# Third of six graph layers: the linear bias times the sum of weights, added to the context in PSUM by VectorE in place of a bias product on TensorE

## What was changed

In the stage that is not closing, the bias product is left out and the linear product starts its PSUM bank itself. VectorE then adds bias times sum of weights (the bank's column D) to the context in PSUM ahead of its statistics, and the statistics wait for that write. The bias row comes once, spread over all partitions, into the first slot of the gain tile, which is loaded during the second stage.

```diff
@@ products (TensorE) of exp_gnn
             pe.wait_ge(S("h_lo"), T("h_lo", K, c - 1))
-            core.bias_product(pe, bH[:, 0:D], bias)
+            if closing:
+                core.bias_product(pe, bH[:, 0:D], bias)
             for kt in range(KT):
                 last = mm3(pe, bH[:, 0:D], [xh[:, kt], xl[:, kt]], [w[:, kt] for w in weights[2]],
-                           False, kt == KT - 1)
+                           kt == 0 and not closing, kt == KT - 1)
@@ ctx_stats (VectorE) of exp_gnn
             dve.wait_ge(S("ctx"), T("ctx", K, c - 2))
-            dve.bn_stats(col(c, ST, 6), bC[c % 2][:, 0:D]).then_inc(S("bn"), 1)
+            context = bC[c % 2]
+            if not closing:
+                if isinstance(K, int) and K == 0 and c == 2:
+                    dve.wait_ge(core.sem("bias_e"), 16)
+                dve.scalar_tensor_tensor(context[:, 0:D], core.gain[:, 0], context[:, D:D + 1], context[:, 0:D],
+                                         op0=ALU.mult, op1=ALU.add).then_inc(S("biased"), 1)
+                dve.wait_ge(S("biased"), T("biased", K, c - 2))
+            dve.bn_stats(col(c, ST, 6), context[:, 0:D]).then_inc(S("bn"), 1)
@@ sync of attention (second stage)
             core.load_weights(sp, n + 1)
+            sp.wait_ge(*prev.every("shifted"))
+            sp.dma_start(core.gain[:, 0], core.bias_in[5].unsqueeze(0).to_broadcast([128, D])).then_inc(core.sem("bias_e"), 16)
```

## What the kernel has to compute

```python
u = u_left * adj_tri + u_left * diag_mask + u_right * swapaxes(adj_tri, 1, 2)
delta_exp_u = exp(u) * adj
attention = delta_exp_u / (sum(delta_exp_u, axis=2, keepdims=True) + 1e-10)
h_lin = einsum('bsh,oh->bso', h, W_lin[l]) + b_lin[l]
ctx = matmul(attention, h_lin)
h = relu(_layer_norm(ctx, ln_a[l], ln_b[l]))      # sigma with ddof=1, eps=1e-3
```

## Baseline

| | before |
|---|---|
| time, median of 3 runs (us) | 2865.74 (2863.84 to 2865.77) |
| the profiled execution's own time (us) | 2861.34 |
| its span (us) | 2859.6 |
| TensorE matmul, busy share of the span | 98% |
| TensorE weight load | 93% |
| VectorE | 81% |
| ScalarE | 58% |
| GpSimd | 73% |
| 1200 to 1300 us (third stage): TensorE, VectorE, ScalarE, GpSimd busy us of 100 | 100.00, 72.71, 45.85, 76.58 |
| 1700 to 1800 us (fourth stage): the same | 100.00, 84.79, 54.56, 87.82 |

### Profiler output for the unedited kernel

One profiled execution on the slowest core, in us unless ns is written; L12 is line 12 of the kernel. 1 busy time (PEld: TensorE's weight loads), 2 busy tenths in 40 slices (PEclk: granted clock), 3 DMA queues, 4 the chain that ended last, 5 costly groups with the idle time before them and its releaser, 6 DMA issues. The chain is left out here.

```text
span 2859.6 us, 74581 instructions
## 1 busy us (share of the span) xinstructions
PE 2803.2 (98%) x20096; PEld 2671.0 (93%) x20096; DVE 2306.5 (81%) x8607; ACT 1668.8 (58%) x4603; POOL 2093.5 (73%) x3054
## 2 busy tenths in 40 slices
PE   7999998999999999999999999999999999999997
PEld 7999997999999998999999999998999999999997
DVE  6888886899999996777777888887777777888887
ACT  4655555888888885444444555554544445555554
POOL 5877775777676776777777888887766667777776
PEclk9999999999999999999999999999999999999998
DMA  6434343333333334333334444444222223333432
GB/s 157 95 93 95 93 96 71 98 81 73 79 73 79 73 77 105 77 82 79 81 78 128 109 107 109 110 105 100 66 66 67 66 64 81 94 95 94 95 94 70
DMA packets 821654, 254.22 MB, mean 89 GB/s; under 512 B 670090, under 2 KB 819364, under 8 KB 821412
## 3 DMA queue, kind: packets, MB, share of 16 engines
q1 hardware_dynamic: 821540, 252.87, 37.2%
HBM read 177.18 MB, written 79.69 MB: 90 GB/s over the span
## 5 line engine op out<-in xcount | busy, mean ns | idle before, releaser
L419 PE MATMUL bank<-even_hi 128*128 128x384 f32 (+1 forms) x1152 | 421.2, 366 | 17.3 <-POOL even_lo L654 16.1
L420 PE MATMUL bank<-even_lo,even_hi 128*128 128x384 f32 (+1 forms) x1152 | 411.2, 357 | 0.0
L421 PE MATMUL bank<-even_hi,even_lo 128*128 128x384 f32 (+1 forms) x1152 | 411.0, 357 | 0.0
L1434 POOL TENSOR_TENSOR e_attn<-e_attn,hs_attn 128x384 f32<-128x384 f32 x256 | 204.0, 828 | 134.0 <-DVE hs_attn L1463 134.0
L1372 ACT ACTIVATE e_attn<-a_attn,hs_attn 128x128 f32<-128x128 f32 x768 | 297.5, 395 | 0.6 <-DVE hs_attn L1474 0.6
L419 PEld LDWEIGHTS bank<-even_hi 128*128 128x128 f32 x1152 | 217.2, 189 | 40.9 <-issue 16.0
L421 PEld LDWEIGHTS bank<-even_hi,even_lo 128*128 128x128 f32 x1152 | 217.0, 188 | 16.8
L420 PEld LDWEIGHTS bank<-even_lo,even_hi 128*128 128x128 f32 x1152 | 217.4, 189 | 5.4
L419 PE MATMUL bank<-last_hi 128*128 128x384 f32 (+1 forms) x576 | 209.8, 364 | 0.0
L420 PE MATMUL bank<-last_lo,last_hi 128*128 128x384 f32 (+1 forms) x576 | 204.9, 356 | 0.0
L421 PE MATMUL bank<-last_hi,last_lo 128*128 128x384 f32 (+1 forms) x576 | 204.6, 355 | 0.0
(11 more groups left out here) (249 smaller groups left out, 10928.9 us busy)
## 6 DMA issues: line engine op xcount, KB each, us to landing
x<-scratch SPq DMA_DIRECT2D x1280, 48.0 KB, 2.3
scratch<-o SPq DMA_DIRECT2D x192, 192.0 KB, 2.3
res<-scratch SPq DMA_DIRECT2D x192, 192.0 KB, 2.4
adj<-adj SPq DMA_DIRECT2D x384, 64.0 KB, 2.0
scratch<-y SPq DMA_DIRECT2D x128, 192.0 KB, 1.9
x<-x SPq DMA_DIRECT2D x256, 48.0 KB, 2.3
res<-x SPq DMA_DIRECT2D x64, 192.0 KB, 2.4
out<-o SPq DMA_DIRECT2D x64, 192.0 KB, 1.9
```

Of the source, the lines that this page charges most:

```text
L419: pe.matmul(out, lhs[0], rhs[0], start=first, stop=False)
L420: pe.matmul(out, lhs[0], rhs[1], start=False, stop=False)
L421: return pe.matmul(out, lhs[1], rhs[0], start=False, stop=last)
L1434: pool.tensor_tensor(ee, ee, m[:, RK, part].unsqueeze(2).to_broadcast([128, KT, N]), ALU.mult)\
```

## A guess before measuring

TensorE sets the third stage's pace, but the pass lengthens each pair's loop 0.6 us against 0.2 us slack: the 11 us saved vanish, 0.4 us a pair, about 12 us, is lost; 2877 us, range 2860 to 2884.

## Measured

Slower: a run takes 0.59% more time than it did.

| | before | after |
|---|---|---|
| median of 4 runs (us) | 2864.79 (2862.21 to 2865.77) | 2881.09 (2879.28 to 2883.92) |
| ratio, with its 95% interval | | 1.0059 (1.0042 to 1.0077) |
| span of the profiled execution (us) | 2859.6 | 2877.6 |
| 1300 to 1400 us (third stage): TensorE, VectorE, ScalarE, GpSimd busy us of 100 | 100.00, 72.51, 45.48, 74.68 | 96.65, 75.88, 43.41, 72.38 |

The account below looks back on a forecast made before the run.

Parts of the forecast that it names:

- the gain on TensorE is 0.17 us a product: Third stage, TensorE: a bias product's successor starts 0.17 us later, so leaving out 64 gives back 11 us if nothing else stops TensorE.
- the gain would vanish in TensorE's wait: TensorE waits ahead of the context product, and the 0.35 us saved per pair of graphs is lost in that wait.
- the pass in even steps lies in the chain: In even steps VectorE's added pass lengthens the slackless chain from the last pair product to eT_lo by 0.6 us.
- the pass in odd steps falls into waits: In odd steps VectorE's added pass should fall into its waits for GpSimd.
- 0.6 us of pass against 0.2 us of slack: Loop of each pair of graphs: 0.4 us more lost ahead of the context product, about 12 us for 32 pairs.
- the strongest way to the other side: GpSimd's work is reordered in time, eT_lo keeps its lead, TensorE never waits: 2855 us; chance of faster 0.15.

## Looking back

### Why the prediction was right, and where its sum was too small

The prediction was 2877 us, slower; 2881.09 us were measured. The cause of the loss: in the third stage a chain through four engines closes on itself once for each pair of graphs. The last pair product on TensorE lets VectorE make its residue and then the context's statistics; GpSimd makes the deviation, VectorE the factors, ScalarE the normalized t, GpSimd the gain, the shift, two masks and the low half of the transposed weights, and TensorE's next context product waits for that. Without the pass this chain takes 12.98 us a pair, and TensorE's own work took 13.12 us. VectorE's pass in even steps lies in the chain with 0.66 us and makes it 13.64 us. 32 x (13.64 - 13.12) is 16.6 us; 16.3 us were measured (2864.79 to 2881.09 us). Part of this closeness is luck: three pairs near the stage's start lose 1.36 us each, and the stage's last pair takes 1.9 us less than before.

- That the gain on TensorE is 0.17 us a product and not its busy 0.34 us: right as a spacing of starts. The Trainium skill says in "Perfetto Trace Analysis", section "Identifying the Most-Contended Engine", that the share of time in matmuls is a poor measure of TensorE's distance from its roofline; the trace agrees, with 0.34 us busy against 0.17 us of spacing.
- That the gain would vanish in TensorE's wait: right. With the bias products put back beside the pass the time of a pair stayed at 13.64 us and the kernel took 2881.42 us.
- That the pass in even steps lies in the chain: right. With passes in even steps alone the time of a pair was 13.64 us as well (2877.35 us). And when GpSimd made the deviation twice in even steps of the kernel before, which lengthens the chain by 0.52 us with TensorE's and VectorE's work unchanged, a pair took 13.48 us and the kernel 2875.04 us.
- That the pass in odd steps falls into waits: right for nearly all pairs. With passes in odd steps alone, and the bias products of the odd graphs left out, the kernel took 2860.66 us, against 2863.81 us before on the same chip. It failed in three pairs near the stage's start, in which VectorE also splits the next weights: passes in odd steps alone took these from 13.28 to 13.93 us each.
- That 0.6 us of pass against 0.2 us of slack lose 0.4 us a pair, 12 us in all and 2877 us: the terms were mis-sized. The pass moves the statistics by 0.66 us (0.62 us of its own and the wait for its write), and only 0.14 us of room count, the difference between TensorE's 13.12 us and the chain's 12.98 us. What the room lacks is mostly TensorE's restart, for which the sum had no term: after a wait the second context matmul starts 0.28 us after the first, without one 0.18 us (medians). The context product followed GpSimd's low half by 0.36 us before and by 0.09 us where it waits (medians), which is 0.27 us of room; less 0.10 us for the restart it is 0.17 us, an estimate. 0.66 - 0.14 is the measured 0.52 us.
- That the strongest way to the other side was 2855 us, all 11 us kept: too much. With neither pass nor bias product the kernel still took 2859.17 us, since the chain's 12.98 us stand in place of TensorE's shorter work. About 32 x 0.14 = 4.5 us were to be had from the bias products in this stage.

The Trainium skill, "VectorE: DVE Perf Modes", section "The TRN2 errata — SBUF-src ops pay a fixed extra latency per instruction", has 120 cycles and the columns divided by the acceleration for PSUM to SBUF, at 0.96 GHz. An estimate from it for the pass, which writes back to PSUM, with an acceleration of one: 504 cycles, 0.525 us. The trace has a median of 0.619 us, so the measurement decides.

### What to carry to other kernels

A TensorE without gaps can be the limit by a small margin: here it was 0.14 us in 13.12 us. Before work is taken from it, follow the chain that returns to it (the last product, what is made of it, the next product that waits for the result) through every engine and compare its length with TensorE's time for one turn: as long as the chain stays as it is, the difference is all that can be won. Work put on an engine with idle time is free only where the chain doesn't pass and the engine has the idle time in that very step. In most pairs the passes of even steps cost 0.52 us and those of odd steps nothing; in the three pairs with other work on VectorE those of even steps cost 0.69 us a pair and those of odd steps 0.65 us.

### What the runs showed of the hardware

- An instruction of VectorE that waits for the write of the one ahead starts 0.04 us after that one's shown end (1256.73 + 0.62 us, then 1257.39 us); one that doesn't wait starts 0.08 us before it (1256.12 + 0.69 us, then 1256.73 us). The statistics themselves started 0.08 us before that end where they had no write to wait for (in the kernel before 1259.98 + 0.69 us, then 1260.59 us). Here the wait for one's own forerunner costs about 0.12 us beside the work.
- GpSimd needs 0.55 us to raise one column of 128 partitions to a power, nearly as long as VectorE's pass over 384 columns (0.62 us). Doing it twice in even steps cost 11 us.
- The pass that applies the rectifier (SBUF to SBUF, 384 columns) took a mean of 0.364 us after and 0.544 us before (1200 to 1400 us), while GpSimd's second mask rose from 0.522 to 0.603 us. It now runs at another time beside GpSimd's work; no run isolated the cause.
